# Graph attention on one core: eight neighbouring rows of x to a partition, column-order masks, and the normalisation on VectorE

### Which function is being tuned?

```python
def reference(x, adj, W, b):            # x 4096x128, adj 4096x4096, W 4x128, b 4
    hw = x[None, :, :] * W[:, None, :]
    e = jnp.einsum('knd,md->knm', hw, x) + b[:, None, None]
    e = jax.nn.leaky_relu(e, negative_slope=0.2)
    alpha = jnp.where(adj == 1, e[0], -9e15)
    alpha = jnp.where(adj == 2, e[1], alpha)     # and 3, 4 alike
    alpha = jax.nn.softmax(alpha, axis=-1)
    return layernorm(x + alpha @ x)              # over the last axis
```

### What was edited?

A partition now holds eight neighbouring rows of x, one for each of eight tiles, instead of two; rows of adj and of the output follow. GpSimd writes its mask in the order in which the columns lie in memory; VectorE, when it adds the mask, reads it with a step of eight elements, and TensorE does so for the first tile. GpSimd keeps only the power -1/2 of the variance, and VectorE normalises, six slots after it has added epsilon (four slots for the last tile but one). The last tile's turned blocks are mixed one unit and two units before its end instead of behind it. SyncE's loop over pairs of tiles is written out.

```diff
-    x_rows = x_d.rearrange("(a p b) d -> p a b d", p=P, b=2)
-    adj_rows = adj_d.rearrange("(a p b) m -> b p a m", p=P, b=2)
-    out_rows = out_d.rearrange("(a p b) d -> b p a d", p=P, b=2)
+    x_rows = x_d.rearrange("(c p k) d -> c p k d", p=P, k=UNITS)
+    adj_rows = adj_d.rearrange("(c p k) m -> k p c m", p=P, k=UNITS)
+    out_rows = out_d.rearrange("(c p k) d -> k p c d", p=P, k=UNITS)
...
         def in_rows(ap):
-            return ap.rearrange("q (a p b) -> q a b p", p=P, b=2)
+            return ap.rearrange("q (p k) -> q k p", k=UNITS)
         def in_blocks(ap):
-            return ap.rearrange("q (a b p) -> q a b p", p=P, b=2)
+            return ap.rearrange("q (k p) -> q k p", p=P)
...
+        NORM_LAG = MIX_LAG + 17
...
@@ sync
-                sp.dma_start(x[:, n * c:n * c + n, :], x_rows[:, n // 2 * c:n // 2 * c + n // 2, :, :]).then_inc(x_loaded[c], 16)
+                sp.dma_start(x[:, n * c:n * c + n, :], x_rows[c, :, :, :]).then_inc(x_loaded[c], 16)
...
-                        sp.dma_start(adj[:, s, :], adj_rows[s, :, bass.ds(j, 1), :]).then_inc(adj_loaded[s], 16)
+                        sp.dma_start(adj[:, s, :], adj_rows[i % UNITS, :, i // UNITS, :]).then_inc(adj_loaded[s], 16)
...
-            over_pairs(sp, pair, peeled=3, drained=3)
+            written_out(pair, drained=3)
...
@@ gpsimd
-                nc.gpsimd.tensor_scalar(in_blocks(mask[:, s, cols]), in_rows(adj[:, s, cols]), -1.0, BIG,
+                nc.gpsimd.tensor_scalar(mask[:, s, cols], adj[:, s, cols], -1.0, BIG,
                                         ALU.add, ALU.mult).then_inc(mask_ready, 1)
...
-            def normalise(i, s):
+            def deviation(i, s):
                 pool.wait_ge(eps_added, i + 1)
                 nc.gpsimd.tensor_tensor(rstd[:, s:s + 1], var_eps[:, s:s + 1], minus_half[:, :],
                                         ALU.pow).then_inc(rstd_ready, 1)
-                pool.wait_ge(rstd_ready, i + 1)
-                if not first(i, 2):
-                    pool.wait_ge(stored[s], 8 * (i - s))
-                settled(pool)
-                nc.gpsimd.tensor_scalar(normed[:, s, :], y[:, s, :], mean_var[:, s, 0:1], rstd[:, s:s + 1],
-                                        ALU.subtract, ALU.mult).then_inc(norm_ready, 1)
...
@@ tensor
-                for out, cols in halves:
-                    nc.tensor.matmul(out, ident_mask[:, :], mask[:, 0, cols], start=False, stop=True)\
-                        .then_inc(scores_ready, 1)
+                rows = in_rows(mask[:, 0, HALF * c:HALF * c + HALF])
+                for h in range(2):
+                    nc.tensor.matmul(halves[h][0], ident_mask[:, :], rows[:, BLOCKS * h:BLOCKS * h + BLOCKS, :],
+                                     start=False, stop=True).then_inc(scores_ready, 1)
...
                     mix_unit(i, g)
-                    if g == UNITS - 1:
+                    if g == UNITS - 1 and not is_last(i):
                         mix_turned(i, off % 2, 0)
+                    if is_last(i) and g == UNITS - 3:
+                        mix_turned(i, off % 2, 0)
+                    if is_last(i) and g == UNITS - 2:
+                        for n in range(1, TURNED):
+                            mix_turned(i, off % 2, n)
...
@@ vector
                 nc.vector.tensor_tensor_reduce(
-                    out=probs[:, s, HALF * c:HALF * c + HALF], in0=score_ps[:, c % 2, :],
-                    in1=mask[:, s, HALF * c:HALF * c + HALF],
+                    out=in_blocks(probs[:, s, HALF * c:HALF * c + HALF]), in0=in_blocks(score_ps[:, c % 2, :]),
+                    in1=in_rows(mask[:, s, HALF * c:HALF * c + HALF]),
                     scale=1.0, scalar=chunk_max[:, s, c - 1:c] if c else -3e38, op0=ALU.add, op1=ALU.max,
                     accum_out=max_of(i, s, c)).then_inc(masked_ready, 1)
...
+            def do_norm(j, r):
+
+                for i, slot in ((TILES - 2, -2), (2 * j + back(r, NORM_LAG)[0], 0)):
+                    off, u = back(r, NORM_LAG + slot)
+                    if u or 2 * j + off != i or not exists(i) or (slot == 0 and i == TILES - 2):
+                        continue
+                    s = i % 2
+                    dve.wait_ge(rstd_ready, i + 1)
+                    if not first(i, 2):
+                        dve.wait_ge(stored[s], 8 * (i - s))
+                    nc.vector.tensor_scalar(normed[:, s, :], y[:, s, :], mean_var[:, s, 0:1], rstd[:, s:s + 1],
+                                            ALU.subtract, ALU.mult).then_inc(norm_ready, 1)
...
                     do_tail(j, r, 4)
+                    do_norm(j, r)
                     do_masked(j, r)
                     do_tail(j, r, 5)
```

More of the change, by code:

```diff
@@ L254, in wait_probT, with is_last @@
                 eng.wait_ge(mixed, UNITS * (k // UNITS_T) + k % UNITS_T + 1)
+        def is_last(tile):
+            return isinstance(tile, int) and tile == TILES - 1
         def exists(tile):
@@ L262, in first @@
             return isinstance(tile, int) and tile < n
[L264 to L271, removed]
         def written_out(pair, drained=2):
@@ L330, in pair @@
                         sp.wait_ge(mask_ready, QUARTERS * i - QUARTERS)
-                        sp.dma_start(adj[:, s, :], adj_rows[s, :, bass.ds(j, 1), :]).then_inc(adj_loaded[s], 16)
+                        sp.dma_start(adj[:, s, :], adj_rows[i % UNITS, :, i // UNITS, :]).then_inc(adj_loaded[s], 16)
                     k = i - STORE_LAG
                     if exists(k):
-                        store(k, j - 3 + s, 1 - s)
+                        store(k, 1 - s)
                     if exists(i - TURN_LAG):
@@ L344, in turn_tile, with store @@
                 sp.dma_start_transpose(turned[:, s, :, :], turn[:, s, :]).then_inc(turned_in[s], 16)
-            def store(k, a, s):
+            def store(k, s):
                 sp.wait_ge(norm_ready, k + 1)
                 settled(sp)
-                sp.dma_start(out_rows[s, :, bass.ds(a, 1), :], normed[:, s, :]).then_inc(stored[s], 16)
-            over_pairs(sp, pair, peeled=3, drained=3)
+                sp.dma_start(out_rows[k % UNITS, :, k // UNITS, :], normed[:, s, :]).then_inc(stored[s], 16)
+            written_out(pair, drained=3)
             sp.wait_ge(flag_ready, 1)
@@ L357, in _ @@
             with sp.If(general > 0):
[L358 to L362, removed]
+                with sp.Fori(0, TILES // UNITS) as a:
+                    for k in range(UNITS):
+                        sp.dma_start(adj[:, 0, :], adj_rows[k, :, bass.ds(a, 1), :]).then_inc(g_adj, 16)
+                        sp.wait_ge(g_norm, UNITS * a + k + 1)
+                        sp.dma_start(out_rows[k, :, bass.ds(a, 1), :], normed[:, 0, :]).then_inc(g_stored, 16)
                 sp.wait_ge(g_stored, 16 * TILES)
@@ L416, in pair @@
                         if c == 1 and exists(i - 3):
-                            normalise(i - 3, 1 - s)
+                            deviation(i - 3, 1 - s)
                         if exists(i + 1):
@@ L426, in _ @@
                 pair(j)
-            normalise(TILES - 1, 1)
+            deviation(TILES - 1, 1)
             pool.wait_ge(flag_ready, 1)
@@ L490, in scores @@
                 nc.tensor.matmul(out, xwT_hi[:, rows], xT_lo[:, cols], start=False, stop=False)
[L491 to L495, removed]
-                        .then_inc(scores_ready, 1)
-                else:
-                    nc.tensor.matmul(out, xwT_lo[:, rows], xT_hi[:, cols], start=False, stop=True)\
-                        .then_inc(scores_ready, 1)
+                nc.tensor.matmul(out, xwT_lo[:, rows], xT_hi[:, cols], start=False, stop=True).then_inc(scores_ready, 1)
             def first_scores(c):
@@ L545, in mix @@
                     mix_unit(i, g)
-                    if g == UNITS - 1:
+                    if g == UNITS - 1 and not is_last(i):
                         mix_turned(i, off % 2, 0)
+                    if is_last(i) and g == UNITS - 3:
[3 more added lines that the diff above has]
+                            mix_turned(i, off % 2, n)
                 for n in range(1, TURNED):
                     off, u = back_t(j, r, MIX_LAG + UNITS + n - 1)
-                    if u == 0 and exists(2 * j + off):
-                        mix_turned(2 * j + off, off % 2, n)
+                    i = 2 * j + off
+                    if u == 0 and exists(i) and not is_last(i):
+                        mix_turned(i, off % 2, n)
             def mix_block(m, hi, lo, begin, end):
@@ L568, in mix_unit @@
                     last = mix_block(g * BLOCKS + k, probT_hi[:, n, P * k:P * k + P], probT_lo[:, n, P * k:P * k + P],
-                                     g == TURNED and k == 0, False)
+                                     g == TURNED and k == 0,
+                                     is_last(i) and g == UNITS - 1 and k == BLOCKS - 1)
                 last.then_inc(mixed, 1)
@@ L577, in mix_turned @@
```

(10 more changed lines are left out.)

### Where does the old version spend its time?

One profiled execution on the slowest core, in us unless ns is written; L12 is line 12 of the kernel. 1 busy time (PEld: TensorE's weight loads), 2 busy tenths in 40 slices (PEclk: granted clock), 3 DMA queues, 4 the chain that ended last, 5 costly groups with the idle time before them and its releaser, 6 DMA issues.

```text
span 477.7 us, 11280 instructions
## 1 busy us (share of the span) xinstructions
PE 447.3 (94%) x3649; PEld 325.2 (68%) x3649; DVE 431.7 (90%) x859; ACT 419.9 (88%) x559; POOL 431.2 (90%) x295
## 2 busy tenths in 40 slices
PE   7869999999999999999999999999999999999974
PEld 6346767766776776776677677667777666777663
DVE  5989999999999999999999999999999999999983
ACT  5889899999898899999888999988898998889981
POOL 1759899999999999999999999999999999999932
PEclk9999999999999999999999999999999999999998
DMA  7973736666855565665567665565647566760140
GB/s 250 409 265 133 243 94 206 226 193 209 206 156 164 204 226 190 215 200 152 168 209 194 216 219 185 158 179 207 226 183 222 181 159 176 213 223 12 44 101 16
DMA packets 78903, 88.80 MB, mean 186 GB/s; under 512 B 68352, under 2 KB 74496, under 8 KB 74496
## 3 DMA queue, kind: packets, MB, share of 16 engines
q1 hardware_dynamic: 78176, 88.09, 58.7%
q10 hardware_dynamic: 672, 0.00, 0.1%
HBM read 69.21 MB, written 2.10 MB: 149 GB/s over the span
## 4 chain that ended last, share of the span: by engine, by line
DVE 35%; issue 28%; PE 27%; ACT 5%; DMA 2%; DVEq 1%; SPq 0%; POOL 0%; POOLq 0%; ACTq 0%
DVE probs L929 16%; PE work_ps L555 9%; DVE probT_lo L878 8%; PE work_ps L557 5%; PE score_ps L489 4%; PE work_ps L535 3%; PE score_ps L498 3%; PE score_ps L490 3%; DVE y_hi L978 2%; DMA x<-in_x 2%; DVE stats L991 2%; ACT probs L739 1%; DVE max_kink L958 1%; ACT probT_hi L769 1%; ACT relu L706 1%
## 5 line engine op out<-in xcount | busy, mean ns | idle before, releaser
L394 POOL TENSOR_TENSOR probs<-probs,relu 128x1024 f32<-128x1024 f32 x93 | 219.7, 2362 | 7.8 <-ACT relu L706 7.8
L388 POOL TENSOR_SCALAR mask<-adj 128x1024 bf16<-128x1024 int32 x128 | 173.3, 1364 | 12.5 <-DMA adj<-in_adj 12.5
L555 PE MATMUL work_ps<-xparts,probT_hi 128*128 128x257 f16 x768 | 149.8, 274 | 3.5 <-DVE probT_lo L878 1.6
L769 ACT ACTIVATE probT_hi<-work_ps 128x512 f16<-128x512 f32 x192 | 113.8, 593 | 39.7 <-PE work_ps L535 33.6
L706 ACT ACTIVATE relu<-probs,relu_bias 128x1024 f32<-128x1024 f32 x124 | 141.9, 1144 | 0.0
L557 PE MATMUL work_ps<-xparts,probT_lo 128*128 128x129 f16 x768 | 139.3, 218 | 0.0
L878 DVE SCALAR_TENSOR_TENSOR probT_lo<-work_ps,probT_hi 128x512 f16<-128x512 f32 x192 | 130.7, 681 | 2.7 <-ACT probT_hi L769 2.2
L535 PEld LDWEIGHTS work_ps<-ident,probs 128*128 128x128 f32 x768 | 95.0, 140 | 35.2 <-issue 0.3
L929 DVE CUSTOM_DVE_ANT_0 probs<-score_ps,mask,chunk_max 128x1024 f32<-128x1024 f32 x93 | 118.6, 1275 | 0.3 <-PE score_ps L498 0.3
L535 PE MATMUL work_ps<-ident,probs 128*128 128x128 f32 x768 | 114.9, 273 | 0.0
L739 ACT ACTIVATE probs<-probs,shift 128x1024 f32<-128x1024 f32 x96 | 110.0, 1146 | 0.0
(11 more groups left out here) (75 smaller groups left out, 371.2 us busy)
## 6 DMA issues: line engine op xcount, KB each, us to landing
adj<-in_adj SPq DMA_DIRECT2D x30, 2048.0 KB, 7.4
adj<-in_adj SPq DMA_DIRECT2D x4, 1024.0 KB, 12.9
x<-in_x SPq DMA_DIRECT2D x4, 512.0 KB, 8.5
out<-normed SPq DMA_DIRECT2D x32, 64.0 KB, 1.6
turned<-turn SPq DMA_TRANSPOSE x32, 3.7
w_col<-in_L_gnn_W ACTq DMA_DIRECT2D x1, 2.0 KB, 4.5
b_all<-in_L_gnn_b ACTq DMA_DIRECT2D x1, 2.0 KB, 6.6
```

The costliest lines, as they stand in the source:

```text
L388: nc.gpsimd.tensor_scalar(in_blocks(mask[:, s, cols]), in_rows(adj[:, s, cols]), -1.0, BIG, ALU.add, ALU.mult).then_inc(mask_ready, 1)
L394: nc.gpsimd.tensor_tensor(part, part, relu[:, c % 2, :], ALU.add).then_inc(leaky_ready, 1)
L555: nc.tensor.matmul(mixed_ps[:, 0:2 * D + 1], hi, xparts[:, m, 0:2 * D + 1], start=begin, stop=False, skip_group_check=True)
L769: nc.scalar.activation(out, trans_ps[:, bank(i, g), :], ACT.Copy, scale=PROB_SCALE).then_inc(high_ready, 1)
```

### What were the times without the change?

| | before |
|---|---|
| time, median of 3 (us) | 479.9 (479.61 to 480.02) |
| the profiled execution's own time (us) | 479.63 |
| its span in the profile (us) | 477.7 |
| granted TensorE clock, mean | 0.996 |
| busy, us and share: TensorE (PE) | 447.3 (94%) |
| VectorE (DVE) | 431.7 (90%) |
| ScalarE (ACT) | 419.9 (88%) |
| GpSimd (POOL) | 431.2 (90%) |
| HBM read, written (MB) | 69.21, 2.10 |

### What happened to the run time?

The edit cost 22.6% of the run time.

The changed kernel takes 588.3 us (587.2 to 589.5) beside 480.0 us before: a ratio of 1.226 (95% interval 1.223 to 1.228), 108 us slower. The profiled execution took 588.26 us, its span is 586.5 us, and the granted TensorE clock has fallen from 0.996 to 0.946.

What follows compares the result with a forecast made beforehand. The prediction took a ring of VectorE and TensorE as the bound, with GpSimd mattering through contention. It summed 479.9 - 20 (leaky step) + 9 (normalisation) - 2 (tail) = 467 us, between 457 and 486.

Steps and rivals of the forecast that it cites:

- the sum: Whole kernel: 479.9 us, less 20 for the leaky step, plus 9 for the normalisation, less 2 in the tail: 467 us.
- column-order masks: GpSimd's masks written in the order of the columns in memory: priced at nothing.
- the ring of engines that wait for one another: Steady tile, about 14.0 us: VectorE masks, takes maxima and splits in order, TensorE mixes, VectorE starts the tail.
- the strongest way to be slower: Leaky step keeps colliding with GpSimd (487 us), or the step-of-eight mask read lengthens VectorE's masking; slower overall: 0.23.
- the normalisation priced at 0.28 us by the statistics of the same tile: Normalisation of 128x128 moved to VectorE: 0.28 us each, 32 times, 9 us added.
- the leaky step's collision with GpSimd: VectorE's leaky step beside two GpSimd masks: falls from 1.88 towards 1.21 us, 0.67 us in some 30 tiles, 20 us off.
- The tail: End of kernel: 1.2 us of matmuls before the reciprocal go, last normalisation saves perhaps 0.8 us; 2 us off.

### Why was the prediction wrong?

It forecast 467 us, between 457 and 486, faster with a chance of 0.72; the kernel took 588.3 us.

**The main cause: VectorE reads the bfloat16 mask with a step of eight elements, 16 bytes.** GpSimd writes the mask in memory order, so the reordering falls to VectorE's read, and the sum priced these column-order masks at nothing. The masking instruction of 1024 elements went from 1.27 to 2.10 us (in a tile's first chunk from 1.19 to 1.97), 124 instructions in all, 101 us of VectorE's time, on the engine that the prediction itself had put first in the ring of engines that wait for one another. In the kernel before, this step alone cost 57.6 us (537.6 us, one run); in the changed kernel, a step of one in its place took 91 us off (497.3 us). It is the size of the step and not the two-dimensional form: rows of 128 with gaps between rows, under the same operation's name, took 1.27 us, and a step of four, 8 bytes, 1.27 us. The runs read only bfloat16, so they do not tell bytes from elements. The Trainium skill's page "Advanced Engine Details and Errata", section "SBUF Cachelines", has the rule: lines of 16 bytes, of which each must be hit twice for full speed. The runs agree, with 1.27 us where two elements that are read lie in 16 bytes and 2.10 us where one does. The prediction did name this as the strongest way to be slower, but gave it no price of its own. The masking's 1.27 us in 124 instructions says what is at stake: each tenth of it is 16 us, more than the whole forecast gain of 13 us.

**The second step that failed: the normalisation priced at 0.28 us by the statistics of the same tile.** Alone on VectorE it takes 0.34 us. But whenever GpSimd is in the middle of an instruction, it ends 0.08 us behind that instruction's end: in the profile of the changed kernel it does so in 29 of 32 tiles, and in the last three GpSimd is idle. Beside a GpSimd mask it took about 0.5 us, beside an addition up to 2.24 us; the mean of all 32 is 1.34 us. It was read as work to be added to VectorE; it is a wait for GpSimd. The Trainium skill's page "SBUF — State Buffer", section "SBUF: two separate sides", says that VectorE, in instructions that need its second pair of ports, and GpSimd lock that pair for a whole instruction, and the other blocks. The ends of the normalisation agree with a wait of that kind, though only 0.08 us of its 0.34 us are left when GpSimd ends. The prediction had seen such a collision in VectorE's leaky step, counted on its end, and did not ask whether the instruction that it moved to VectorE would collide too. And it sits between a tile's result and the masking of another tile's last chunk, on which TensorE and ScalarE wait. Put back on GpSimd, it gave back 13.1 us with a step of one (484.2 us) and 45.3 us with the step of eight (543.0 us, one run). So of the 108.3 us 57.6 belong to VectorE's step alone, 45.3 to the normalisation with the step in place, and 5.4 to the rest. With the step of eight it meets an addition in about every second tile and TensorE waits up to 2.8 us; behind two such waits its granted clock was 0.52 and 0.76 over 7 us. Over the whole run the clock was 0.946, and 0.995 with the normalisation back on GpSimd; the clock's share of the 45 us was not measured by itself.

**Right in mechanism, wrong in size: the leaky step's collision with GpSimd.** With the normalisation off GpSimd, VectorE's own leaky step fell from 1.88 to 1.21 us, as forecast, and it rose to 1.88 us again with the normalisation put back and a step of one. But 20 us were counted, the whole 0.67 us in each of 30 tiles. Where tiles of one run can be compared, those without the collision followed each other in 13.62 us instead of about 14.0: 0.3 to 0.4 us a tile of the 0.67, which would be some 11 us (an estimate from these few tiles). The trace of before already had a tile of that kind, 13.61 us beside 13.95. In the changed kernel with a step of one nothing of it reached the end: VectorE then waits 0.78 us a tile for ScalarE's copy of the turned block and 0.24 us for another, and spends 0.76 us on the normalisation, so that a tile took 14.25 us instead of 13.97.

**The tail: 2 us counted, nothing saved.** The sum took off 1.2 us of matmuls, by mixing the last tile's turned blocks earlier, and 0.8 us of the last normalisation. (These matmuls start at 469.58 us in the trace before, so they were 1.5 us; the sum's 1.2 us start too late.) With the normalisation on VectorE, SyncE, which works in order, issued the last tile's transposing DMA behind a store that had waited for the normalisation (572.71 and 573.24 us), 2.8 us after its blocks were ready (570.47 us); the turned blocks moved forward then waited for it, with the last units behind them. From the last split to the reciprocal it took 2.4 us instead of 2.3. With a step of one and the normalisation on GpSimd the same order took 2.0 us (473.64 to 475.68), 0.3 us less than before: TensorE waited for nothing in the last 5 us before the reciprocal, so there was no further gap that the turned blocks could fill. The last normalisation did end 0.7 us sooner behind the reciprocal's start, but from its end to the end of the span it took 0.8 us more.

**Not in the sum at all: TensorE's first tile.** It takes the mask through a matmul, with the same step: 1070 ns instead of 378, eight times, 5.5 us at the start, where little covers it; the granted clock fell there too (0.77 from 12 to 16 us, 1.00 before). The second tile's masking began 4.6 us later. With a step of one on VectorE and the normalisation on GpSimd it began 4.3 us later, nearly the whole 4.6 us by which that kernel is slower than before. Without a step on either engine, and the normalisation on VectorE, it began as early as before, and the kernel took 494.5 us (one run) instead of 497.3, 2.8 us less and not 4.3: there TensorE waited 1.4 us for the turned blocks in the tail.

The layout with eight rows to a partition, the larger packets of x and the written-out SyncE queue were not tried alone; between them nothing is left over that these runs could show, though a gain of one and a loss of another could cancel.

### What carries over to other kernels?

When a change moves a strided access from one engine to another, work out the step, in elements and in bytes, for the engine that gets it, and price the access before anything else if the other engines wait for that engine. An instruction moved to VectorE to relieve GpSimd can block on GpSimd itself: look at what GpSimd does at that moment, and put it where no other engine waits behind it. Price a relief by tiles that already run without the collision, from start to start, not by the instruction's own duration.

### What did the runs show of the hardware?

- VectorE's addition and maximum over 128x1024, score in PSUM and a bfloat16 mask in SBUF: 1.27 us with the mask at steps of one and of four elements, 2.10 to 2.11 us at a step of eight.
- A bfloat16 matmul with 512 moving columns took 378 ns with a step of one and 1070 ns with a step of eight: a factor of 2.8, where VectorE's masking paid 1.65. Two of them in a row took 0.59 and 1.96 us.
- VectorE's normalisation of 128x128 float32 in SBUF took 0.34 us with GpSimd idle; in the other 29 of 32 tiles of the changed kernel it ended 0.08 to 0.09 us behind GpSimd's running instruction and took up to 2.24 us.
- GpSimd's mask over 128x1024 int32 took 1044 ns in memory order in the changed kernel and 1139 ns in the kernel before, where it read in a step of two (medians).
